# The graph layer of a four-layer graph network, laid out anew on shared accumulation banks

## The chip, the cores and the metric

The kernel runs on all 8 cores of one Trainium2 chip, each core with an eighth of the batch and no traffic between cores. The metric is the device time of the slowest core in microseconds (us); lower is better.

## The reference, cut to what matters

128 graphs of 128 nodes with 256 features, and one 128x128 boolean adjacency per graph, pass through three masked attention layers (4 heads of 64) and then one graph layer (8 heads of 32). Each layer ends in `layernorm(x + layer(x))`. The change touches the fourth layer:

```python
keep = ~adj[..., 0:1]
m = x @ map_w.T + map_b                      # 256 features, 8 heads of 32
n = m / max(norm of each head of m, 1e-8)
cos = n @ n.T * ~adj ; cos_adj = cos > 0.1   # per head, 128x128
q, k = m @ q_w.T + q_b, m @ k_w.T + k_b
p = softmax(where(adj, -1e10, q @ k.T / sqrt(32))) * keep
a = cos_adj * p                              # the gated probabilities
v = x @ gcn_map_w.T + gcn_map_b
out = relu((a @ v @ gcn_W.T) / (a.sum(-1) + 1))
x = layernorm(x + out)
```

## The kernel before, in words

A core has 16 graphs. They are taken two at a time (GB = 2), which is one **unit**; there are 8 units, four times two "streams" s = 0, 1. All data is fp32. Every projection splits both operands into a high and a low part and sums three products over two halves of the features, so one 128x512 result takes 12 matmuls with 256 columns each (`split_product`, L424 to L431). The three attention layers run on both streams in turn and are not changed, but for the last pass, beside which the first unit of the graph layer is started.

Each engine has a program of its own, with the order of the work written out by hand, and the engines meet at semaphores. TensorE's results land in 8 accumulation banks of 128x512, four per stream (`psum[s]`). ScalarE and VectorE read them; GpSimd works from the other memory only.

For one unit of the graph layer:

- TensorE transposes x (`graph_transpose_x`, four 128x128 transposes into one bank). ScalarE copies out the high part, VectorE forms the low part.
- TensorE projects m (`graph_project_m`), q and k (`project_t`) and the values (`graph_values`). VectorE adds the map bias (`graph_m`, L1203) and the value bias (`graph_v`, L1220), ScalarE adds those of q and k (`graph_q`, `graph_k`).
- The norms: ScalarE squares m, VectorE sums each head's squares (`head_squares`), ScalarE takes a logarithm and an exponential (`inverse_norms`, L952 and L954), GpSimd caps the result and multiplies (`normalised`, L385 and L389), TensorE transposes the rows (`transpose_m`), ScalarE copies them out (`m_out`).
- The scores: `pairs(t, s, half, p)` makes scores and cosines of two heads for both graphs, 16 small matmuls with 32 rows each (L682). For each head VectorE masks the scores and takes their maxima (`graph_maxima`, L1233), ScalarE exponentiates (`graph_exps`, L961), VectorE multiplies with the gate `cos > 0.1` (`gate`, L1243).
- `transpose_gates` (L691) transposes the gated probabilities, four full 128x128 transposes per pair of heads. VectorE and ScalarE copy them out, `gated_values` (L708, 32 matmuls) multiplies with the values, `transpose_out` (L719) turns the result, and VectorE scales it (`output_rows`), GpSimd adds x, and the layer norm follows.

Units overlap: a step of the loop projects unit `new`, scores unit `second` and finishes unit `third`. `pairs(new, 0, 0)` already runs at the end of the step that projected the unit. As the two streams have banks of their own, unit n's scores lie in the banks of its stream, and unit n+1's projections in the others.

Of the kernel before, what the change touches and what calls it, by code (L numbers as in the profile page):

```python
# [22 lines left out]
P = 128  # L23
# [10 lines left out]
def build(nc, x, adj, attn_w, attn_bo, gcn_w, gcn_cols, gcn_map_rows, gcn_tail, out):  # L34
# [13 lines left out]
    WM, WMQ, WMK, WG = range(4)  # L48
    RAW_MT, RAW_M, RAW_QT, RAW_KT = range(4)

    with ExitStack() as ctx:
# [16 lines left out]
        value_rows = sb("value_rows", [P, D])  # L68
# [6 lines left out]
        map_rows = sb("map_rows", [P, D])  # L75
# [21 lines left out]
        m_raw = per_stream("m_raw", [P, GF])  # L97
# [25 lines left out]
        gates_t = [[probs_t_all[:, s, half].rearrange("p (b h i) -> p b h i", b=GB, h=H) for half in range(2)]  # L123
                   for s in range(STREAMS)]
        probs_t = [gates_t[s][0] for s in range(STREAMS)]
# [6 lines left out]
        GT_BANK = ((0, 2), (0, 3))  # L132
        XT_BANK = (1, 0)
        HP = P // 2

        def gate_column(half, p, i):

            return (i % GB) * 2 + i // GB if (half, p) == (1, 1) else i
# [50 lines left out]
        m_psum, m_ready, sq_ready = sems("m_psum"), sems("m_ready"), sems("sq_ready")  # L189
        m_raw_ready, norm_cap_ready = sems("m_raw_ready"), sems("norm_cap_ready")  # L190
        mt_psum, ss_ready, ss_log_ready = sems("mt_psum"), sems("ss_ready"), sems("ss_log_ready")
        inv_norm_ready, n_ready = sems("inv_norm_ready"), sems("n_ready")

        pair_psum = [sems(f"pair{p}_psum") for p in range(2)]
        gate_ready = [sems(f"gate{b}_ready") for b in range(GB)]
        gt_psum = [sems(f"gt{b}_psum") for b in range(GB)]
        gt_ready = [sems(f"gt{b}_ready") for b in range(GB)]
        g_out_psum = sems("g_out_psum")
        out_t_ready = sems("out_t_ready")
        out_rows_psum = sems("out_rows_psum")  # L200
        scale_step = sems("scale_step")
        scaled_ready = sems("scaled_ready")
# [38 lines left out]
        def _(sp):  # L241
# [20 lines left out]
            def load_graph_weights():  # L262
# [5 lines left out]
                sp.dma_start(map_rows[:], gcn_map_rows).then_inc(graph_raw_loaded, 16)  # L268
# [36 lines left out]
        def _(pool):  # L305
            credit(pool, n_ready, norm_cap_ready)
# [74 lines left out]
            def normalised(t, s):  # L381


                pool.wait_ge(inv_norm_ready[s], t + FULL)
                pool.tensor_scalar(norm_cap[s][:], inv_norm[s][:], INV_NORM_MAX, 1.0, ALU.min, ALU.mult).then_inc(norm_cap_ready[s], 1)  # L385
                pool.wait_ge(norm_cap_ready[s], t + FULL)
                pool.wait_ge(m_raw_ready[s], t + FULL)
                pool.wait_ge(mt_psum[s], t + FREED)
                pool.tensor_tensor(n_rows[s][:].rearrange("p b (h d) -> p (b h) d", d=DK),  # L389
                                   m_raw[s][:].rearrange("p (h d) -> p h d", d=DK),  # L390
                                   norm_cap[s][:].unsqueeze(2).to_broadcast([P, GB * GH, DK]), ALU.mult).then_inc(n_ready[s], 1)

            def output_sum(t, s):

                pool.wait_ge(scaled_ready[s], t + FULL)
# [6 lines left out]
            normalised(*unit(0))  # L402
            norm_rows(LAST - 1, 1)
            norm_rows(LAST, 0)


            for step in range(UNITS + 3):
                new, second, third, fourth = (unit(step - lag) for lag in range(4))
                if new and new != unit(0):
                    normalised(*new)  # L410
                if fourth and fourth != unit(UNITS - 1):
                    norm_rows(ATTN_ITS + fourth[0], fourth[1])
                if second and second != unit(UNITS - 1):
                    output_sum(*second)
                if step == 0:

                    norm_rows(LAST, 1)
# [3 lines left out]
        def _(pe):  # L421
# [186 lines left out]
            def graph_transpose_x(t, s):  # L608

                wait_x(pe, ATTN_ITS + t, s)  # L610
                if (t, s) == unit(0):

                    pe.wait_ge(probs_ready[0][s], LAST + FULL)
                elif t == 0:

                    pe.wait_ge(y_ready[s], ATTN_ITS + FREED)
                else:

                    pe.wait_ge(gate_ready[0][s], t * 2 + FREED)
                transpose_rows(s, XT_BANK[(t, s) == unit(0)], x_rows[:, t, s]).then_inc(xt_psum[s], 1)  # L620

            def wait_xt(t, s):

                pe.wait_ge(xt_hi_ready[s], ATTN_ITS + t + FULL)
                pe.wait_ge(xt_lo_ready[s], ATTN_ITS + t + FULL)

            def graph_project_m(t, s):

                wait_xt(t, s)
                pe.wait_ge(gt_ready[1][s], t * 3 + FREED)  # L630
                project_rows(s, 3, xt[s], WM, g_part).then_inc(m_psum[s], 1)

# [6 lines left out]
            def graph_project_k(t, s):  # L639

                wait_xt(t, s)
                if (t, s) == unit(0):
                    pe.wait_ge(y_ready[s], ATTN_ITS + FREED)
# [780 lines left out]
```

## Time and profile before

| | |
|---|---|
| device time, three runs | 385.01, 387.11 and 421.9 us, median 387.11 us |
| profiled execution, span of the slowest core | 384.0 us (all cores 382.3 to 384.0) |
| what lies around the span, against the median | 3.1 us |
| TensorE busy | 351.0 us, 91% of the span |
| VectorE, ScalarE, GpSimd busy | 274.3 us, 259.2 us, 133.1 us |
| three attention layers | to about 220 us |
| last attention pass beside the first unit's preparation | 219.6 to 234.6 us |
| graph layer's steps and the end | 234.6 to 384.0 us |

A busy time is the sum of what the engine's instructions took. Matmuls overlap, so a busy TensorE says little by itself; the distance from the start of one block of matmuls to the start of the next is the better measure of what the block costs, and is used here.

### The profile page before, as it was taken

What the parts mean: (1) busy time and instruction counts of PE and PEld (TensorE: products, weight loads), DVE (VectorE), ACT (ScalarE), POOL (GpSimd) and SP (SyncE); (2) the same over time, 40 slices, a digit from 0 to 9 for tenths busy, and PEclk for the clock granted to TensorE, in tenths of its full rate; (3) what the DMA queues carried; (4) which work ended last, traced back from release to release, by engine and by line L of the source; (5) the groups of instructions that cost most, each with busy time, mean ns of one, the idle gap of its engine ahead of it and who ended that gap; (6) DMA issues with size and microseconds to landing.
All of it is one profiled execution on the core that took longest, in us unless ns stands there. A gap on an engine that the chain in (4) does not pass through costs nothing.

```text
span 384.0 us, 11380 instructions; the slowest of 8 cores (382.3 to 384.0 us)
## 1 busy us (share of the span) xinstructions
PE 351.0 (91%) x3964; PEld 319.8 (83%) x3964; DVE 274.3 (71%) x1312; ACT 259.2 (67%) x957; POOL 133.1 (35%) x195
## 2 busy tenths in 40 slices
PE   7799999999999999999999998889898989898862
PEld 6799999999999999999999997778776868777641
DVE  3567888776788877766776685767677686868863
ACT  1486776777777777686766765758576756667751
POOL 1244665444565554323352424102030312222121
PEclk9999999999999999999999999999999999999955
DMA  7810000040000006000000000000000000000002
GB/s 183 259 41 2 2 3 1 21 106 3 2 2 3 2 3 163 8 2 1 3 3 2 3 3 0 2 3 3 3 0 29 6 27 27 3 29 3 27 6 79
DMA packets 11960, 10.18 MB, mean 27 GB/s; under 512 B 2944, under 2 KB 11904, under 8 KB 11904
## 3 DMA queue, kind: packets, MB, share of 16 engines
q1 hardware_dynamic: 11904, 9.46, 8.8%
q8 instruction: 32, 0.52, 0.6%
q14 instruction: 24, 0.20, 0.2%
HBM read 7.36 MB, written 2.10 MB: 25 GB/s over the span
## 4 chain that ended last, share of the span: by engine, by line
PE 69%; DVE 10%; issue 7%; ACT 6%; POOL 5%; DMA 2%; SPq 0%; DVEq 0%; POOLq 0%; ACTq 0%
PE psum L431 43%; PE psum L463 7%; PE psum L530 6%; PE psum L507 6%; ACT probs_all L961 4%; DVE probs_all L1243 3%; PE psum L691 3%; DVE probs_all L1233 2%; DMA raw_w<-in_attn_w 2%; POOL y_sum L397 2%; POOL n_rows L389 2%; DVE scaled L1275 1%; DVE v_rows L1220 1%; PE psum L547 1%; PE psum L719 1%
## 5 line engine op out<-in xcount | busy, mean ns | idle before, releaser
L853 ACT ACTIVATE probs_all<-probs_all,neg_max 128x128 f32<-128x128 f32 x192 | 74.1, 390 | 1.6 <-DVE neg_max L1077 1.6
L961 ACT ACTIVATE probs_all<-probs_all,neg_max 128x128 f32<-128x128 f32 x128 | 49.7, 392 | 21.8 <-DVE neg_max L1233 21.8
L330 POOL TENSOR_TENSOR probs_all<-probs_all,rcp 128x512 f32<-128x512 f32 x24 | 25.0, 1040 | 92.5 <-DVE rcp L1087 92.5
L351 POOL TENSOR_SCALAR x_rows<-y_sum,neg_mean,rstd 128x256 f32<-128x256 f32 x62 | 38.9, 635 | 50.2 <-ACT rstd L879 50.2
L1077 DVE CUSTOM_DVE_ANT_0 probs_all<-psum,attn_mask 128x128 f32<-128x128 f32 x192 | 42.4, 285 | 0.0
L853 ACT ACTIVATION_READ_ACCUMULATOR probs_all<-probs_all,neg_max 128x1 f32 x192 | 36.3, 189 | 0.0
L870 ACT ACTIVATE ot_hi<-psum 128x512 fp32r<-128x512 f32 x24 | 14.3, 597 | 32.4 <-PE psum L530 32.4
L1233 DVE CUSTOM_DVE_ANT_0 probs_all<-psum,graph_mask 128x128 f32<-128x128 f32 x128 | 29.6, 286 | 8.4 <-PE psum L682 7.9
L1243 DVE SCALAR_TENSOR_TENSOR probs_all<-psum,probs_all 128x128 f32<-128x128 f32 x128 | 30.6, 286 | 6.0 <-ACT probs_all L961 5.7
L691 PE MATMUL psum<-ident,probs_all 128*128 128x128 f32 x128 | 21.9, 296 | 13.8 <-DVE probs_all L1243 13.4
L339 POOL TENSOR_TENSOR x_keep<-x_rows,bias_rows 128x512 f32<-128x512 f32 x24 | 31.1, 1297 | 5.2 <-DMA bias_rows<-in_attn_bo 3.6
L1096 DVE COPY probs_t_all<-psum 128x512 f32<-128x512 f32 x24 | 16.6, 691 | 22.7 <-PE psum L463 22.7
L397 POOL TENSOR_TENSOR y_sum<-scaled,x_rows 128x512 f32<-128x512 f32 x7 | 9.0, 1282 | 67.2 <-DVE scaled L1275 67.2
L691 PEld LDWEIGHTS psum<-ident,probs_all 128*128 128x128 f32 x128 | 14.0, 145 | 20.6 <-DVE probs_all L1243 19.6
L431 PE MATMUL psum<-xt_hi,w_hi 128*128 128x256 f32 x128 | 27.5, 296 | 0.7 <-DVE xt_lo L1065 0.6
L431 PE MATMUL psum<-xt_hi,g_hi 128*128 128x256 f32 x128 | 27.7, 298 | 0.0
L818 ACT ACTIVATE xt_hi<-psum 128x512 fp32r<-128x512 f32 x24 | 14.3, 597 | 19.1 <-PE psum L463 19.0
L507 PE MATMUL psum<-kt,qt 64*128 64x128 f32 x384 | 26.8, 279 | 0.0
L1087 DVE RECIPROCAL rcp<-row_sum 128x4 f32<-128x4 f32 x48 | 8.5, 177 | 25.1 <-ACT probs_all L853 25.1
L530 PE MATMUL psum<-probs_t_all,v_rows 128*64 128x128 f32 x384 | 26.3, 279 | 0.0
L431 PE MATMUL psum<-xt_lo,g_hi 128*128 128x256 f32 x128 | 25.8, 283 | 0.0
L431 PE MATMUL psum<-xt_lo,w_hi 128*128 128x256 f32 x128 | 25.7, 282 | 0.0
(125 smaller groups left out, 1053.7 us busy)
## 6 DMA issues: line engine op xcount, KB each, us to landing
x_rows<-in_x SPq DMA_DIRECT2D x8, 256.0 KB, 5.1
raw_w<-in_attn_w SPq DMA_DIRECT2D x2, 1024.0 KB, 7.6
out<-x_rows SPq DMA_DIRECT2D x8, 256.0 KB, 2.3
raw_w<-in_gcn_w SPq DMA_DIRECT2D x1, 1024.0 KB, 7.4
raw_w<-in_attn_w SPq DMA_DIRECT2D x2, 256.0 KB, 4.7
raw_w<-in_attn_w SPq DMA_DIRECT2D x1, 512.0 KB, 7.8
bias_rows<-in_attn_bo SPq DMA_DIRECT2D x3, 128.0 KB, 2.7
mask_words<-in_adj SPq DMA_DIRECT2D x8, 32.0 KB, 5.5
```

What stands on the lines that cost most here:

```text
L339: pool.tensor_tensor(x_keep[s][:].rearrange("p (b f) -> p b f", b=GB), x_rows[:, it % NT, s], bias_rows[:].unsqueeze(1).to_broadcast([P, G ...
L351: last = pool.tensor_scalar(x_rows[:, it % NT, s, b], y_sum[s][:, b * D:(b + 1) * D], neg_mean[s][:, b:b + 1], rstd[s][:, b:b + 1], ALU.ad ...
L431: last = pe.matmul(dst, left[a](c), right[b](c), start=(k == 0), stop=(k == n - 1))
L463: return pe.transpose(psum[s][:, bank + a, o * HP:(o + 1) * HP], rows[half], ident[half, half])
L507: last = pe.matmul(psum[s][:, SC0 + r, o:o + N], qt[s][rows, c, b * N:(b + 1) * N], kt[s][rows, c, b * N:(b + 1) * N], start=True, stop=True)
L530: last = pe.matmul(psum[s][r * DH:(r + 1) * DH, WK0, o:o + N], v_rows[s][:, v:v + DH], probs_t[s][:, r, c * GB + b, :], start=True, stop=True)
L691: last = pe.transpose(psum[s][:, GT_BANK[half][p], o:o + N], probs[s][:, p, i, :], ident[:])
L853: last = act.activation(probs[s][:, b, h, :], probs[s][:, b, h, :], ACT.Exp, scale=-1.0, bias=neg_max[s][:, b * H + h:b * H + h + 1], accu ...
L961: last = act.activation(probs[s][:, p, i, :], probs[s][:, p, i, :], ACT.Exp, scale=-1.0, bias=neg_max[s][:, p * 4 + i:p * 4 + i + 1], accu ...
L1077: last = dve.tensor_tensor_reduce(probs[s][:, r, h, :], psum[s][:, SC0 + r, h * N:(h + 1) * N], attn_mask[:, it % NT, s, h % GB], 1.0, FAR ...
L1233: last = dve.tensor_tensor_reduce(probs[s][:, p, i, :], psum[s][:, 2 * p + q, b * N:(b + 1) * N], graph_mask[:, t, s, b], 1.0, FAR, ALU.ad ...
L1243: last = dve.scalar_tensor_tensor(probs[s][:, p, i, :], psum[s][:, 2 * p + q, o:o + N], THRESHOLD, probs[s][:, p, i, :], ALU.is_gt, ALU.mu ...
```

## The change

The graph layer's code is written anew on all engines.

- **Banks.** `psum[0]` becomes WORK for both streams: banks 0 and 1 hold the transposed x, then map and value rows, then q and k; banks 2 and 3 hold the transposed normalised rows, the transposed gates, and the output. `psum[1]` becomes SCORE for both streams: bank r holds scores and cosines of head r of the current half. Tiles in the other memory go by u % 2.
- **Projections.** m and the values come from one product with 512 columns for each graph, `graph_map_value(u, b)`: 12 matmuls of 512 columns in place of 24 of 256. VectorE adds both biases in one instruction for each graph (`map_value_rows`).
- **Squares** move from ScalarE to GpSimd, and GpSimd's multiplication to normalised rows is two instructions of 256 elements.
- **Transposes** of x and of the gates are made of 64-row halves (`transpose_half`, two for each 128x128), and are copied out of two banks at once.
- **Scores.** `job(u, half, p)` makes the same 16 matmuls as `pairs`, and waits for the gates of the two heads whose banks it takes. Gates are transposed once for each half, eight 128x128 together.
- **Order.** All four programs are reordered; a unit's products for scores begin only in the step after its projection.

```diff
+            def graph_map_value(u, b):
+                s = u % 2
+                pe.wait_ge(g_xt_hi_ready, u + 1)
+                pe.wait_ge(g_xt_lo_ready, u + 1)
...
+                split_product(
+                    WORK[:, b, :],
+                    [lambda c, v=v: v[:, c, b * N:(b + 1) * N] for v in xt[s]],
+                    [lambda c, w=w: w[:, WM:WG + 1, c, :] for w in g_part]).then_inc(g_mv_psum, 1)
...
+            def transpose_n(u):
+                s = u % 2
+                pe.wait_ge(n_rows_ready, u + 1)
...
+            def job(u, half, p):
...
+                if (half, p) == (0, 0):
+                    pe.wait_ge(g_q_ready, u + 1)
+                    pe.wait_ge(g_k_ready, u + 1)
+                    pe.wait_ge(g_n_ready, u + 1)
+                if (u, half) == (0, 0):
+                    pe.wait_ge(y_ready[1], LAST + FULL)
+                else:
+                    pe.wait_ge(job_gate, 4 * (2 * u + half) - 2 + 2 * p)
...
 # TensorE, the loop
+            for step in range(1, UNITS + 2):
+                new, cur, old = step, step - 1, step - 2
+                    graph_transpose_x(new)
+                    job(cur, 0, 0)
+                    job(cur, 0, 1)
+                    transpose_gates(old, 1)
+                    graph_map_value(new, 0)
+                    gated_values(old)
+                    job(cur, 1, 0)
+                    graph_map_value(new, 1)
+                    transpose_out(old)
+                    job(cur, 1, 1)
+                    transpose_gates(cur, 0)
+                    graph_project_q(new)
+                    graph_project_k(new)
+                    transpose_n(new)
 # ScalarE, the loop
+                    graph_xt_hi(new)
+                    graph_exps(cur, 0, 0)
+                    gates_high(old, 1)
+                    graph_exps(cur, 0, 1)
+                    graph_exps(cur, 0, 2)
+                    out_copy(old)
+                    graph_exps(cur, 0, 3)
+                    graph_exps(cur, 1, 0)
+                    graph_exps(cur, 1, 1)
+                    gates_high(cur, 0)
+                    graph_exps(cur, 1, 2)
+                    graph_q(new)
+                    graph_exps(cur, 1, 3)
+                    inverse_norms(new)
+                    graph_k(new)
+                    graph_n(new)
+                    rstd_of(ATTN_ITS + old // STREAMS, old % STREAMS)
 # VectorE, the loop
+                    graph_xt_lo(new)
+                    job_maxima(cur, 0, 0)
+                    job_maxima(cur, 0, 1)
+                    gates_low(old, 1)
+                    job_maxima(cur, 0, 2)
+                    job_maxima(cur, 0, 3)
+                    job_gates(cur, 0, 0)
+                    map_value_rows(new, 0)
+                    job_gates(cur, 0, 1)
+                    output_scale(old)
+                    job_gates(cur, 0, 2)
+                    job_maxima(cur, 1, 0)
+                    job_maxima(cur, 1, 1)
+                    job_gates(cur, 0, 3)
+                    map_value_rows(new, 1)
+                    output_rows(old)
+                    job_maxima(cur, 1, 2)
+                    job_maxima(cur, 1, 3)
+                    gates_low(cur, 0)
+                    job_gates(cur, 1, 0)
+                    job_gates(cur, 1, 1)
+                    head_squares(new)
+                    job_gates(cur, 1, 2)
+                    statistics(ATTN_ITS + old // STREAMS, old % STREAMS)
+                    job_gates(cur, 1, 3)
 # GpSimd, the loop
+                    norm_rows(ATTN_ITS + older // STREAMS, older % STREAMS)
+                    squares(new)
+                    output_sum(old)
+                    normalised(new)
```

## Rows read from the trace of the kernel before

**Rows 1.** Window of 18 us in the steady steps: TensorE, weight loads, VectorE, ScalarE, GpSimd, clock.

```profile
286.00:304.00 18.00, 15.84 (x184) 13.66 (x182) 13.49 (x79) 12.21 (x50) 3.86 (x6) 1.00 0.05 16
```

**Rows 2.** Timeline of TensorE in one steady step: start, us, what, count.

```profile
288.30 0.71 PE L682 MATMUL psum<-kt,qt 32*128 32x128 f32 x8
...
293.62 0.66 PE L691 MATMUL psum<-ident,probs_all 128*128 128x128 f32 x4 [0.78 <-DVE probs_all L1243]
294.03 0.49 PE L431 MATMUL psum<-xt_hi,g_hi 128*128 128x256 f32 x2
...
298.28 0.49 PE L431 MATMUL psum<-xt_hi,g_hi 128*128 128x256 f32 x2
...
301.24 0.46 PE L463 MATMUL psum<-ident,n_rows 64*128 64x64 f32 x8 [0.19 <-POOL n_rows L389]
301.64 0.50 PE L431 MATMUL psum<-g_hi,xt_hi 128*128 128x256 f32 x2
...
303.25 0.71 PE L682 MATMUL psum<-kt,qt 32*128 32x128 f32 x8
...
304.34 1.38 PE L691 MATMUL psum<-ident,probs_all 128*128 128x128 f32 x8
305.56 0.60 PE L439 MATMUL psum<-ident,x_rows 128*128 128x128 f32 x4
306.10 0.71 PE L682 MATMUL psum<-kt,qt 32*128 32x128 f32 x8
```

**Rows 3.** Timeline of TensorE in the attention layers, transposes by halves.

```profile
108.07 0.46 PE L463 MATMUL psum<-ident,x_rows 64*128 64x64 f32 x8
...
219.61 0.71 PE L463 MATMUL psum<-ident,probs_all 64*128 64x64 f32 x16
...
220.25 0.66 PE L439 MATMUL psum<-ident,x_rows 128*128 128x128 f32 x4
```

**Rows 4.** Timeline of ScalarE: copies, exponentials and the norms' logarithm.

```profile
108.63 0.60 ACT L818 ACTIVATE xt_hi<-psum 128x512 fp32r<-128x512 f32 x1 [0.74 <-PE psum L463]
...
299.06 0.30 ACT L952 ACTIVATE log_sq<-head_sq,floor_col 128x16 f32<-128x16 f32 x1
...
300.08 0.84 ACT L934 ACTIVATE qt<-psum,fused_b 128x256 f32<-128x256 f32 x2 [0.48 <-PE psum L431]
300.81 0.40 ACT L961 ACTIVATE probs_all<-probs_all,neg_max 128x128 f32<-128x128 f32 x1
...
301.58 0.39 ACT L961 ACTIVATE probs_all<-probs_all,neg_max 128x128 f32<-128x128 f32 x1
```

**Rows 5.** Timeline of GpSimd: the two instructions of `normalised`.

```profile
299.69 0.27 POOL L385 TENSOR_SCALAR norm_cap<-inv_norm 128x16 f32<-128x16 f32 x1 [1.35 <-ACT inv_norm L954]
300.05 1.05 POOL L389 TENSOR_TENSOR n_rows<-m_raw,norm_cap 128x512 f32<-128x512 f32 x1
```

**Rows 6.** Timeline of VectorE: a gate, a maximum, a copy.

```profile
293.05 0.29 DVE L1243 SCALAR_TENSOR_TENSOR probs_all<-psum,probs_all 128x128 f32<-128x128 f32 x1 [0.26 <-ACT probs_all L961]
...
294.11 0.28 DVE L1233 CUSTOM_DVE_ANT_0 probs_all<-psum,graph_mask 128x128 f32<-128x128 f32 x1
...
294.32 0.69 DVE L1252 COPY probs_t_all<-psum 128x512 f32<-128x512 f32 x1
```

**Rows 7.** Core 4: TensorE's pause, and windows around it (granted clock third from last).

```profile
238.94 0.48 PE L431 MATMUL psum<-g_hi,xt_hi 128*128 128x256 f32 x2 [0.98 <-ACT xt_hi L811]
```

```profile
239.50:240.00 0.50, 0.50 (x5) 0.50 (x4) 0.18 (x2) 0.28 (x1) 0.00 (x0) 0.50 0.00 0
242.50:243.00 0.50, 0.50 (x5) 0.50 (x3) 0.25 (x4) 0.22 (x1) 0.00 (x0) 0.63 0.00 0
```

**Rows 8.** Core 2 in the end of the kernel.

```profile
366.81 1.22 PE L682 MATMUL psum<-kt,qt 32*128 32x128 f32 x8 [0.69 <-ACT probs_t_all L973]
...
375.44 0.60 ACT L981 ACTIVATE out_t<-psum 128x512 f32<-128x512 f32 x1 [1.35 <-PE psum L708]
...
376.10 1.12 PE L719 MATMUL psum<-ident,out_t 128*128 128x128 f32 x4 [0.77 <-ACT out_t L981]
```

More of the change, by code:

```diff
@@ L401, in _ @@
             normalise(LAST, 1)
-            normalised(*unit(0))
             norm_rows(LAST - 1, 1)
+            squares(0)
             norm_rows(LAST, 0)
[L407 to L415, printed above, removed]
+            normalised(0)
+            for step in range(1, UNITS + 3):
+                new, old, older = step, step - 2, step - 3
+                if 0 <= older < UNITS - 1:
+                    norm_rows(ATTN_ITS + older // STREAMS, older % STREAMS)
+                if new < UNITS:
+                    squares(new)
+                if 0 <= old < UNITS - 1:
+                    output_sum(old)
+                if new < UNITS:
+                    normalised(new)
+                if step == 1:
                     norm_rows(LAST, 1)
@@ new lines, in job @@
+            def job(u, half, p):
+                s = u % 2
+                if (half, p) == (0, 0):
[4 more added lines that the diff above has]
+                    pe.wait_ge(y_ready[1], LAST + FULL)
+                else:
+                    pe.wait_ge(job_gate, 4 * (2 * u + half) - 2 + 2 * p)
+                for left, right, o in ((qt, kt, 0), (m_rows, m_rows, GB * N)):
+                    for b in range(GB):
+                        nodes = slice(b * N, (b + 1) * N)
+                        for r in (2 * p, 2 * p + 1):
+                            rows = slice(r * DK, (r + 1) * DK)
+                            last = pe.matmul(SCORE[:, r, o + b * N:o + (b + 1) * N], left[s][rows, half, nodes],
+                                             right[s][rows, half, nodes], start=True, stop=True)
+                last.then_inc(job_psum, 1)
@@ new lines, in gated_values @@
+            def gated_values(u):
+                s = u % 2
+                pe.wait_ge(gates_low_ready, 2 * u + 2)
+                pe.wait_ge(gates_high_ready, 2 * u + 2)
+                for half in range(DC):
+                    for b in range(GB):
+                        o = (half * GB + b) * N
+                        for r in range(4):
+                            v = (4 * half + r) * DK
+                            last = pe.matmul(WORK[r * DK:(r + 1) * DK, 2, o:o + N], map_value[s][:, b, 1, v:v + DK],
+                                             gates_t[s][half][:, b * 4 + r, :], start=True, stop=True)
+                last.then_inc(g_out_psum, 1)
@@ L1260, in output_scale, with gates_low @@
+            def gates_low(u, half):
+                dve.wait_ge(gates_psum, 2 * u + half + 1)
+                dve.tensor_copy(halves(flat_gates[u % 2][half])[:, 0], WORK[:, 2, :].rearrange("p (g i) -> p g i", i=HP)) \
+                   .then_inc(gates_low_ready, 1)
+            def output_scale(u):
+                t, s = unit(u)
+                dve.wait_ge(job_gate, 8 * u + 8)
                 dve.tensor_tensor(total[s][:], gate_sum[s][:].rearrange("p b h -> p (b h)"),
[L1261 removed]
```

617 lines of the change are left out of this document (270 added, 347 removed).

## The prediction

> **What bounds the kernel now.** I read the windows first: in a steady stretch of 18 us TensorE is busy 15.8, VectorE 13.5 and ScalarE 12.2, at the full granted clock of 1.00 [rows 1]. So no other engine can hide TensorE's losses for long. The timeline of TensorE shows the period: the same `pairs` block starts at 288.30 and 306.10, so a step takes 17.80 us [rows 2], six times over. I add up its blocks from start to start [rows 2]: four `pairs` at 1.09 (303.25 to 304.34) are 4.4; four projections at 1.61 (301.64 to 303.25) are at most 6.4, really some 6.3; gate transposes 4 x 0.41 (293.62 to 294.03) 1.6; the normalised rows 0.40; x 0.54; the output the same; `gated_values` about 1.3. That is 15.1 us. The other 2.7 are pauses shorter than 1 us each, mostly for a gate, as the mark of 0.78 shows. TensorE sets the step, with the loop of maxima, exponentials and gates close behind.
>
> **TensorE's work after.** `job` is `pairs` under another name: 4.4. Projections of q and k stay, 3.1. Map and values are 12 matmuls of 512 columns. The nearest row is 12 of 256 in 1.61 [rows 2]: twice that is the upper bound, 3.2, if nothing is saved by having fewer. If the first-block surplus (some 0.1) and the cost that doesn't grow with columns are saved once, it is 2.7; I take 2.8, since the 256-column products run at 0.12 us each against 0.107 for 256 columns at 2.4 GHz. The Trainium skill ("TensorE: Matmul & The Clock Gate", Back-to-back issue gap) puts the fixed part of a warm matmul at only about 2.5 ns. By that the merge would save just 0.03 us of column time; by the rows it saves 0.15 and a block start. Neither sum decides anything here. Sixteen half transposes take 0.64 (219.61 to 220.25) [rows 3], against 0.82 for eight full ones, and two such blocks make 1.3 in place of 1.6. Eight halves of x take 0.3 to 0.4 against 0.54 [rows 2, 3]. Sum: 4.4 + 3.1 + 2.8 + 1.3 + 1.3 + 0.4 + 0.5 + 0.35 = 14.1 us, 1.0 less than before. VectorE and ScalarE do about what they did (squares, 0.5 us, leave ScalarE for GpSimd, which has time). If TensorE had no more pauses than now, the step would be 16.8.
>
> **Where the new wait is.** `transpose_n(new)` stands last in TensorE's step, right behind q and k, and nothing is queued there to cover it. It needs the normalised rows, and `inverse_norms` is queued on ScalarE behind `graph_q(new)` and `graph_exps(cur, 1, 3)`. Counted from the start of q on TensorE:
> - q on TensorE to its copy on ScalarE: 298.28 to 300.08 = 1.80 [rows 2, 4];
> - the copy of q: 0.73; two exponentials (one head, two graphs): 300.81 to 301.58 = 0.77 [rows 4];
> - logarithm and exponential to GpSimd: 299.06 to 299.69 = 0.63 [rows 4, 5];
> - cap 0.36, multiplication to TensorE's start 300.05 to 301.24 = 1.19, and 0.1 for making it two instructions [rows 2, 5]; bounds 0 and 0.3.
>
> Together 5.6 us (5.4 to 5.8). q and k keep TensorE busy for 3.1 of them. **So TensorE stands for 2.5 us in every step.** After it come 0.4 of transposes, then 0.3 of x, and then the second wait: ScalarE reaches the copy of the transposed rows 0.56 after their start (108.07 to 108.63), and TensorE goes on 0.66 after the copy's start (375.44 to 376.10) [rows 3, 4, 8]. That is 1.22 us from `transpose_n` to `job(0,0)`, 0.5 of it a pause. Before, `transpose_m` was followed by a projection and `pairs`, which covered it.
>
> **One step, walked through** from `transpose_n` at 0, each wait taken where the programs' order puts it: job(0,0) 1.22; job(0,1) 2.3; gate transposes of the old unit 3.4; map and value of graph 0 at 4.0; gated values 5.4. job(1,0) waits for the second gate on VectorE, whose queue is: two maxima from 2.8 (a head is 2 x 0.21), the copy of old gates at 4.15 (behind TensorE's transposes; its row says 0.69, of which I count 0.6 before the next instruction starts), two maxima, a gate, the bias addition of the same size, the gate at 6.65 [rows 6]; with 0.57 from a gate to TensorE (293.05 to 293.62) [rows 2, 6] it starts at 7.2, a pause of 0.5. Then map and value of graph 1 at 8.3, output 9.7, job(1,1) 10.2, gate transposes 11.3, q 11.9, k 13.5, end 15.0, and `transpose_n` 11.9 + 5.6 = **17.5**. So with the clock held the step is 17.5 against 17.8: the 1.0 us of saved work turns into waiting. The lower bound is 15.1, if the normalised rows came in time; the upper, with 0.1 more for each of six handoffs, 18.1.
>
> **The ends of the layer.** In the preparation beside the last attention pass the same blocks in the new order end in `transpose_n(0)` at about 236.3. The first step has no old unit but the same chain, and by the same walk takes 16.2, so `transpose_n(1)` starts at 252.5. Before it started 53.4 us (three steps of 17.80) ahead of 301.24 [rows 2], at 247.8, since `pairs` of unit 0 had already run. That costs 4.7. Six steps give back 6 x 0.3 = 1.8. The drain, walked the same way to the last store, is 28.5 us from the last `transpose_n` against 29.4: minus 0.9. Sum with the clock held: +2.0, a span of 386.0.
>
> **The clock.** On core 4 TensorE ran small 32-row products and transposes and then stood 0.98 us; half a microsecond into the next products the granted clock was at the lower level (1.2 GHz of 2.4), and rose again only at about 242.7, some 3.2 us later [rows 7]. Two more of the eight cores show the same there. In the steady steps, where no pause reaches 0.8, no core fell. In the end of the kernel, after several pauses of 0.3 to 0.8 between small products, the clock fell at 366 and stayed low to the end [rows 8]. In the changed step, TensorE stands 2.5 us, does 0.7 of transposes, stands 0.5, and then has only small products and transposes until map and value at 4.0: a weaker stretch than core 4's. I expect the clock to fall in nearly every step on every core. The price by rows: at the lower level eight small products take 1.22 instead of 0.71 [rows 2, 8], and any block takes up to twice its time, so a low stretch of 3.2 us loses 1.6 of TensorE's work. The wait of 0.5 at job(1,0) takes in some of it, as VectorE's queue is late as well when the products are. I take 1.3 a step; bounds 0 (no fall) and 3.0 (it stays low twice as long). Seven steps: +9.1. The drain, low for longer: +1.5. **Span 386.0 + 9.1 + 1.5 = 396.6**, 12.6 over 384.0; added to the median of 387.1 it is **399.7 us**.
>
> **Rivals.**
> - *The clock holds.* For it: core 2 had the same pause of 1 us near 238 without falling. Then the sum is 387.1 + 2.0 = 389.1, no measurable change. It decides from the point where the pause of 2.5 us isn't enough to lower the clock.
> - *The clock stays low for two stretches a step,* since what follows a fall is small products, and in the drain of before these didn't raise it. 387.1 + 2.0 + 7 x 3.0 = 410.
> - *The normalised rows are in time* (the other side): ScalarE runs ahead, because the exponentials of head 3 and q's copy find their inputs earlier, and GpSimd's work hides behind k. Then the step is TensorE's, 15.1 with one pause: seven steps at 2.4 less than 17.5, the clock held: 389.1 - 16.8 = 372. Against it: ScalarE's copy of q can't start before q is made, and 5.6 against 3.1 us leaves no room. A part of it, 16.5 a step, would give 382.
>
> **Chances.** Forecast 0.53; clock holds 0.24; two stretches 0.16; rows in time 0.07. A measurement of this kernel tells 2% (7.7 us) from nothing. Faster by over 2% only in the last case, 0.05. Within 2% are the clock held, the rest of the last case, and a small part of the forecast: 0.26. Slower 0.69. The range goes from 386.5, below the clock-held case, to 409, which takes in part of the two-stretch case.
>
> **What would show it.** After: a pause of about 2.5 us on TensorE ahead of `transpose_n`, ended by GpSimd's normalised rows, in each step; one of 0.5 ahead of `job(0,0)`, ended by ScalarE's copy; a step of 18.5 to 19.5; the granted clock at 0.8 to 0.9 over a step. A granted clock of 1.00 in the steady steps shows the clock part wrong. A pause under 1 us ahead of `transpose_n` shows the chain wrong. `transpose_n(1)` well before 252 would show the walk of the preparation wrong.

## The result, and the profile after

The changed kernel takes **428.05 us** (median of 4 runs, 426.27 to 430.78) against 386.06 for the kernel before in the same session (three runs, 385.01 to 387.11). The ratio is 1.110, 95% interval 1.105 to 1.115: slower by 11%, where 399.7 (386.5 to 409) had been forecast. In this and in the later sessions some runs, such as that of 421.9 us of the kernel before, had one die at a lower clock through the whole program; the times and ratios in the text and the table leave them out, and only the trace of e4 comes from such a run.

The head of the profile page, of the slowest core (1):

```profile
span 424.5 us, 11343 instructions; the slowest of 8 cores (419.9 to 424.5 us)
...
PE 373.3 (88%) x4028; PEld 334.4 (79%) x4028; DVE 271.6 (64%) x1312; ACT 255.5 (60%) x941; POOL 142.3 (34%) x211
...
PEclk9999999999999999999999895857668696866655
```

The span grew by 40.5 us (384.0 to 424.5). From the 23rd slice on, about 230 us in, the granted clock drops to 5 to 8 tenths and comes back, over and over. Before, it dropped only in the last two slices. TensorE is busy for longer although it has less to do: that is the clock, not the work.

Next the windows of core 1 from one start of `transpose_n` to the next (columns: stretch, length, then busy time of TensorE, weight loads, VectorE, ScalarE, GpSimd, then granted clock). They answer to [rows 1], a steady step of before, with 17.80 at 1.00:

```profile
237.82:253.98 16.16, 11.81 (x133) 9.78 (x132) 11.10 (x73) 10.87 (x43) 2.55 (x5) 0.98 0.00 1
253.98:277.73 23.75, 19.22 (x184) 15.80 (x185) 13.06 (x78) 11.59 (x45) 4.99 (x9) 0.72 0.00 1
...
324.90:346.87 21.97, 17.80 (x184) 14.73 (x185) 12.97 (x78) 11.59 (x45) 5.00 (x9) 0.77 0.04 14
...
369.45:394.55 25.10, 20.94 (x185) 17.33 (x186) 13.27 (x78) 11.59 (x45) 4.99 (x9) 0.66 0.04 12
```

The first step keeps its clock (0.98) and takes 16.16 us; 16.2 was forecast. The six that follow take 140.57 together, 23.43 on average. VectorE and ScalarE are busy for 13.1 and 11.6 in each of them, whatever the clock. The difference to before is in three places: `transpose_n(1)` starts at 253.98 instead of 247.8 (+6.1), the six steps take 140.6 instead of 106.8 (+33.8), and from the last `transpose_n` to the end it is 29.95 instead of 29.4 (+0.5).

TensorE's timeline around `transpose_n(1)` (start, duration, instruction, count, and in brackets the pause ahead with what ended it) answers to [rows 2, 3]:

```profile
245.11 0.73 PE L439 MATMUL psum<-g_hi,xt_hi 128*128 128x512 f32 x2
...
246.71 0.71 PE L694 MATMUL psum<-kt,qt 32*128 32x128 f32 x8
...
247.81 0.71 PE L471 MATMUL psum<-ident,probs_all 64*128 64x64 f32 x16
248.45 0.51 PE L439 MATMUL psum<-xt_hi,g_hi 128*128 128x256 f32 x2
...
253.98 0.69 PE L471 MATMUL psum<-ident,n_rows 64*128 64x64 f32 x8 [2.39 <-POOL n_rows L392]
254.46 0.64 PE L471 MATMUL psum<-ident,x_rows 64*128 64x64 f32 x8
255.56 1.23 PE L694 MATMUL psum<-kt,qt 32*128 32x128 f32 x8 [0.46 <-ACT m_rows L966]
...
259.64 1.22 PE L439 MATMUL psum<-g_hi,xt_hi 128*128 128x512 f32 x2
...
265.82 0.71 PE L694 MATMUL psum<-kt,qt 32*128 32x128 f32 x8 [1.67 <-DVE probs_all L1249]
```

- The pause ahead of `transpose_n` is there, 2.39 us, ended by GpSimd's normalised rows. It is 2.39 to 2.42 on every core ahead of units 1 to 7. From q (248.45) it is 5.53 us, against 5.6 forecast.
- Six products of 512 columns take 1.60 (245.11 to 246.71), so twelve take 3.2: the upper bound of the forecast, not the 2.8 it took. Sixteen half transposes take 0.64, as in [rows 3].
- Behind the pause a block of eight small products takes 1.23 instead of 0.71, as in [rows 8].
- `job(1,0)` at 265.82 waits 1.67 us for a gate; 0.5 was forecast. At the full clock this pause is 1.30 (e1, e4), and 0.48 with a third tile (f3).

The granted clock (third number from the end) by half microseconds in the same step answers to [rows 7]:

```profile
253.00:253.50 0.50, 0.00 (x0) 0.00 (x0) 0.00 (x0) 0.02 (x1) 0.50 (x2) 0.99 0.00 0
253.50:254.00 0.50, 0.02 (x2) 0.02 (x2) 0.00 (x0) 0.00 (x0) 0.50 (x2) 0.50 0.00 0
...
263.00:263.50 0.50, 0.50 (x16) 0.47 (x12) 0.00 (x0) 0.00 (x0) 0.00 (x0) 0.50 0.00 0
263.50:264.00 0.50, 0.50 (x20) 0.36 (x12) 0.00 (x0) 0.00 (x0) 0.00 (x0) 0.77 0.00 0
...
267.00:267.50 0.50, 0.50 (x2) 0.40 (x3) 0.47 (x5) 0.00 (x0) 0.00 (x0) 0.64 0.00 0
...
270.50:271.00 0.50, 0.50 (x9) 0.50 (x10) 0.35 (x1) 0.00 (x0) 0.50 (x1) 0.94 0.00 0
```

In this step the clock falls to its lower level while TensorE stands, two microseconds into the pause, and stays there for 10 us, although TensorE is busy for 8.84 of the 9.30 us from 254.00. It rises at about 263.7, falls again at 267.2 behind the pause ahead of `job(1,0)`, and rises at 270.5. That is 13 us of low clock in one step. With two levels (1.00 and 0.50) the mean says the same: 2 x (1 - 0.72) x 23.75 = 13.3. Forecast: 3.2.

VectorE's timeline shows why `job(1,0)` waits so long:

```profile
261.41 0.29 DVE L1249 SCALAR_TENSOR_TENSOR probs_all<-psum,probs_all 128x128 f32<-128x128 f32 x1
...
264.66 0.69 DVE L1213 TENSOR_TENSOR map_value<-psum,row_bias 128x512 f32<-128x512 f32 x1 [2.95 <-PE psum L726]
265.26 0.28 DVE L1249 SCALAR_TENSOR_TENSOR probs_all<-psum,probs_all 128x128 f32<-128x128 f32 x1
```

L1213 is `map_value_rows(new, 0)`. It waits not for its own products (L439) but for the gated products of the old unit (L726): there are two `map_value` tiles, the new unit's is that of the old one, and `gated_values(old)` still reads it. The gates that `job(1,0)` needs are queued behind it.

### The profile page after: what moved, and what is told of

Same layout as the page of the kernel before. It is cut to its first block, busy times and chain, and to the rows that moved or that the text cites. A ratio compares the mean times of both kernels' runs of the same rounds, so it can differ in the third digit from the quotient of the medians.

```text
span 424.5 us, 11343 instructions; the slowest of 8 cores (419.9 to 424.5 us)
## 1 busy us (share of the span) xinstructions
PE 373.3 (88%) x4028; PEld 334.4 (79%) x4028; DVE 271.6 (64%) x1312; ACT 255.5 (60%) x941; POOL 142.3 (34%) x211
## 4 chain that ended last, share of the span: by engine, by line
PE 58%; issue 26%; POOL 6%; DVE 4%; ACT 3%; DMA 2%; SPq 0%; DVEq 0%; POOLq 0%; ACTq 0%
PE psum L439 34%; PE psum L471 7%; PE psum L538 6%; PE psum L515 5%; PE psum L694 2%; POOL n_rows L392 2%; POOL y_sum L403 2%; DMA raw_w<-in_attn_w 2%; POOL square L380 1%; ACT m_rows L966 1%; PE psum L726 1%; PE psum L555 1%; POOL x_rows L344 1%; DVE probs_all L1249 1%; DVE probs_all L1238 1%
## 5 line engine op out<-in xcount | busy, mean ns | idle before, releaser
L694 PE MATMUL psum<-kt,qt 32*128 32x128 f32 x256 | 29.9, 379 | 13.8 <-DVE probs_all L1249 9.8
L1238 DVE CUSTOM_DVE_ANT_0 probs_all<-psum,graph_mask 128x128 f32<-128x128 f32 x128 | 29.4, 287 | 17.9 <-PE psum L694 17.9
L694 PEld LDWEIGHTS psum<-kt,qt 32*128 32x128 f32 x256 | 23.8, 254 | 20.5 <-DVE probs_all L1249 13.6
L380 POOL TENSOR_TENSOR square<-map_value 128x512 f32<-128x512 f32 x8 | 8.3, 1039 | 89.9 <-DVE map_value L1213 89.9
L471 PE MATMUL psum<-ident,probs_all 64*128 64x64 f32 x640 | 31.5, 247 | 4.4 <-DVE probs_all L1249 3.5
L471 PEld LDWEIGHTS psum<-ident,probs_all 64*128 64x128 f32 x640 | 26.7, 158 | 7.7 <-DVE probs_all L1249 3.6
L1096 DVE COPY probs_t_all<-psum 128x512 f32<-128x512 f32 x24 | 16.6, 691 | 23.0 <-PE psum L471 23.0
L439 PE MATMUL psum<-xt_hi,w_hi 128*128 128x256 f32 x128 | 27.5, 296 | 0.7 <-DVE xt_lo L1065 0.6
L439 PE MATMUL psum<-xt_hi,g_hi 128*128 128x256 f32 x128 | 27.8, 299 | 0.0
L694 PE MATMUL psum<-m_rows 32*128 32x128 f32 x256 | 26.8, 342 | 0.0
L439 PE MATMUL psum<-xt_lo,g_hi 128*128 128x256 f32 x128 | 25.9, 284 | 0.0
```

The costliest lines, as they stand in the source:

```text
L439: last = pe.matmul(dst, left[a](c), right[b](c), start=(k == 0), stop=(k == n - 1))
L471: return pe.transpose(psum[s][:, bank + a, o * HP:(o + 1) * HP], rows[half], ident[half, half])
L694: last = pe.matmul(SCORE[:, r, o + b * N:o + (b + 1) * N], left[s][rows, half, nodes], right[s][rows, half, nodes], start=True, stop=True)
L1238: last = dve.tensor_tensor_reduce(job_probs[half][:, b, r], SCORE[:, r, b * N:(b + 1) * N], graph_mask[:, t, s, b], 1.0, FAR, ALU.add, ALU ...
```

## The experiments

All kernels and the kernel before ran on one chip within each session. The kernel before took 386.06, 385.6, 387.2 and 386.0 us in the four sessions (result; e1 to e4; f1 to f4; g1 and g2), so a difference between sessions can be off by 1 to 2 us. "Clock" is the range of the cores' means over these runs; a step is from one `transpose_n` to the next at a granted clock of 1.00 where one was shown.

| kernel | us | ratio, 95% | clock | step at 1.00 |
|---|---|---|---|---|
| before | 385 to 388 | 1 | .972-.985 | 17.80 |
| changed | 428.05 | 1.110 [1.105, 1.115] | .865-.889 | none |
| e1 | 402.2 | 1.043 [1.038, 1.048] | .942-.966 | 17.99 |
| e2 | 413.9 | 1.074 [1.069, 1.079] | .932-.952 | 18.89 |
| e3 | 427.5, one run | none | .881-.911 | 19.88 (core 7) |
| e4 | 397.0, one run | none | .918-.958 | 16.24 |
| f1 | 413.6 | 1.067 [1.062, 1.073] | .875-.920 | none |
| f2 | 396.4 | 1.023 [1.019, 1.028] | .962-.980 | 18.18 |
| f3 | 382.5 | 0.990 [0.986, 0.993] | .934-.979 | 15.40 |
| f4 | 381.2 | 0.985 [0.981, 0.990] | .944-.980 | 15.41 |
| g1 | 402.7 | 1.043 [1.040, 1.045] | .978-.986 | 19.80 |
| g2 | 381.1 | 0.986 [0.982, 0.989] | .945-.984 | 15.41 |

**e1: the pause filled.** Eighteen full-array products (128x128 weights, 256 columns) that nobody reads, between k and `transpose_n`, into a score bank that is free then (`filler` is such a block of products with its wait).

```
                     graph_project_k(new)
+                    filler(new % 2, 8 * cur + 5, 3)
                     transpose_n(new)
```

> The changed kernel with 18 more full-array products (256 columns each, about 2.1 us at the full clock) on TensorE between q and k and the transposes of the normalised rows, in each of the seven steps; their result is overwritten and no other engine sees them. The pause of 2.40 us shrinks to about 0.3, and nothing on the chain of handoffs moves. Theory (the pause lowers the clock, and the lowered clock is what costs): across 48 steps of the changed kernel a step takes about 17.4 us plus 0.45 for each us at the lower level, so steps fall from 23.4 to 17.3 to 17.8, the granted clock in them is above 0.95, and the time falls by 35 to 42 us to 386 to 393. Rival 1 (the handoffs and in-order queues make the step, the clock is a by-product): no change, 428. Rival 2 (half transposes and 512-column products with small products lower the clock by themselves): the clock still falls in the light stretch, steps of 21 to 23 us, 410 to 425.

402.2 us, 26 less than the changed kernel, though it does more. Core 3, first the timeline of TensorE, then the windows of two steps:

```profile
277.23 0.46 PE L471 MATMUL psum<-ident,n_rows 64*128 64x64 f32 x8 [0.27 <-POOL n_rows L392]
...
278.58 0.71 PE L694 MATMUL psum<-kt,qt 32*128 32x128 f32 x8 [0.64 <-ACT m_rows L977]
...
284.83 0.71 PE L694 MATMUL psum<-kt,qt 32*128 32x128 f32 x8 [1.30 <-DVE probs_all L1260]
```

```profile
277.23:296.75 19.52, 17.31 (x203) 14.74 (x204) 12.97 (x78) 11.48 (x45) 5.02 (x9) 0.91 0.04 15
334.28:352.27 17.99, 15.79 (x202) 13.68 (x203) 12.87 (x78) 11.49 (x45) 5.00 (x9) 1.00 0.05 16
```

The chain is the same (5.53 from q at 271.70 to `transpose_n`), the standing is gone and so is most of the low clock. A step at the full clock is 17.99: this is the changed kernel's step without the clock, forecast at 17.5. Every other step still takes 19.52 at 0.91: on core 3 the clock falls at 286.3, behind the pause of 1.30 at `job(1,0)`. That, and a step at the full clock above the expected 17.3 to 17.8, is why the time missed the expected 386 to 393.

**e2: work behind the pause instead.** The pause stays; twelve full-array products come between the transposes of x and `job(0,0)`.

```
+                if 0 < cur < UNITS:
+                    filler(cur % 2, 8 * (cur - 1) + 5, 2)
                 if cur < UNITS:
                     job(cur, 0, 0)
```

> The changed kernel with 12 more full-array products (1.4 us at the full clock) in each step, but behind the pause: after the transposes of x, ahead of the first products for scores. The pause of 2.40 us stays. Theory (the pause lowers the clock, and small products behind it keep it low): the clock falls all the same, the products delay the scores by about 0.9 to 2.3 us, and the low time of about 13 us a step shrinks to 7 to 10, so steps of 21 to 23 us, 412 to 428. Rival 1 (more work anywhere keeps the clock up): low time under 3 us a step, 395 to 400. Rival 2 (how long the clock stays low doesn't hang on what follows): low time as before, steps of 24.5 to 26, 435 to 445.

413.9 us: faster by 14 than the changed kernel with twelve more products in each step, and within the expected 412 to 428. A typical step of core 3:

```profile
295.95:316.37 20.42, 16.71 (x197) 14.42 (x197) 12.96 (x78) 11.48 (x45) 5.01 (x9) 0.92 0.04 14
```

```profile
297.00:298.00 1.00, 1.00 (x7) 1.00 (x6) 0.01 (x1) 0.93 (x4) 0.35 (x1) 0.50 0.00 0
...
300.00:301.00 1.00, 1.00 (x26) 1.00 (x25) 0.07 (x1) 0.00 (x0) 0.00 (x0) 0.89 0.47 162
```

The pause is still 2.40 and the clock still falls, here at 296.8, which is 0.9 us after TensorE starts again, but it is back after 3.3 us (2 x 0.08 x 20.42; 7 to 10 had been expected), the length of core 4's stretch in [rows 7], where full products also came at once. So more products alone don't keep the clock up; in this kernel full products behind the pause shorten its low stretch.

**e3: the pause alone, in the kernel before.** Two more GpSimd multiplications into a spare tile ahead of the normalised rows.

```
+                for i in range(2):
+                    pool.wait_ge(spare_done, (t * STREAMS + s) * 2 + i)
+                    pool.tensor_tensor(spare[:]..., m_raw[s][:]..., norm_cap[s][:]..., ALU.mult).then_inc(spare_done, 1)
                 pool.tensor_tensor(n_rows[s][:]...
```

> The kernel before with two more GpSimd multiplications (1.05 us each, into a spare tile) ahead of the normalised rows of each unit, so that TensorE stands about 2.2 us longer ahead of their transposes. Chain of waits alone: 17.8 + 2.1 = 19.9 us a step, granted clock 1.00, 386.6 + 7 x 2.1 = 401. Theory (a pause of over 2 us lowers the clock in any order of the work): the clock falls in most steps, for 3 to 7 us since a projection follows the transposes there, which adds 1 to 3 us a step: 406 to 422.

427.5 us, from one run, higher than any of the expectations and as slow as the changed kernel. Core 1:

```profile
297.77 0.69 PE L470 MATMUL psum<-ident,n_rows 64*128 64x64 f32 x8 [2.31 <-POOL n_rows L396]
298.40 0.79 PE L438 MATMUL psum<-g_hi,xt_hi 128*128 128x256 f32 x2
...
301.25 1.23 PE L689 MATMUL psum<-kt,qt 32*128 32x128 f32 x8
...
308.02 0.79 PE L438 MATMUL psum<-g_hi,xt_hi 128*128 128x256 f32 x2
```

```profile
232.71:251.57 18.86, 14.20 (x144) 12.79 (x145) 10.97 (x68) 11.11 (x42) 7.01 (x13) 1.00 0.00 1
297.77:321.64 23.87, 20.92 (x176) 18.72 (x177) 13.31 (x78) 12.06 (x47) 5.90 (x9) 0.71 0.04 12
```

A pause of 2.3 us in each step of a kernel whose steady steps have none over 0.8 gives the changed kernel's steps: 23.9 us at 0.71. Twelve full-array products of 256 columns follow the pause here (298.40 to 301.25), then small work to 308.02, then a block of twelve again. The clock is at the lower level through all of it and rises at 310.8 only. Not every pause does it: on core 7 two steps with the same pause (2.31 and 2.32 us) took 19.88 and 19.85 us at 1.00 and 0.99, so a step of this kernel with the clock held is 19.9 us, as the chain of waits alone says.

**g1: e3 with its pause filled** (run later, beside its own runs of before). Eighteen full-array products into the bank that the transposes write next:

```
                 pe.wait_ge(k_ready[s], ATTN_ITS + t + FULL)
+                for _ in range(3):
+                    split_product(psum[s][:, 1, 0:GB * N], ...)
                 pe.wait_ge(n_ready[s], t + FULL)
```

> The kernel before with the pause of e3 (two more GpSimd multiplications ahead of the normalised rows, which makes TensorE stand 2.3 us ahead of the transposes of the normalised rows in each step) and, inside that pause, eighteen full-array products of 256 columns into the bank that these transposes write next, overwritten by them. The products use nothing that another instruction waits for, so the chain of dependences is that of e3 unchanged. If the lower clock after a pause makes most of e3's loss (my theory), this run should come out near the price of the chain alone: eight steps at 18.9 us instead of 17.8, some 395 us, 30 less than e3, with the granted clock at 1.00 in the steady steps. If e3's loss were the wait itself, or the lower clock came from the products and not from standing, it would stay at 420 to 430. If the extra products themselves load the chip enough to slow the clock in another way, the granted clock would stay under 0.95 although the pause is under 0.5 us.

402.7 us, with the clock at 1.00 from 252 to 371 us:

```profile
272.08:291.89 19.81, 17.88 (x195) 15.60 (x194) 13.13 (x78) 11.74 (x45) 4.73 (x6) 1.00 0.01 2
...
252.28:371.10 118.82, 107.23 (x1166) 93.55 (x1166) 78.89 (x468) 71.97 (x278) 33.03 (x43) 1.00 0.03 11
```

The steady steps are at 1.00 on all eight cores. The expectation of 395 missed: the step is 19.80 instead of 18.9. 18.86 was the first step, which has no third unit; e3's own steps at the full clock were 19.88 and 19.85. The dependences of e3 are all still there and cost at most 16.6 us (402.65 less 386.02); the other 25 of e3's 42 us were the clock. As in e1 against the changed kernel, the two kernels differ in idle products alone.

**e4: the chain started earlier.** q ahead of `job(1,1)` on TensorE, its copy and the norms ahead of the gates' copy and the last exponentials on ScalarE, `head_squares` ahead of the last maxima on VectorE. TensorE's part:

```
+                if new < UNITS:
+                    graph_project_q(new)
                 if cur < UNITS:
                     job(cur, 1, 1)
                     transpose_gates(cur, 0)
                 if new < UNITS:
-                    graph_project_q(new)
                     graph_project_k(new)
```

> The changed kernel reordered so that the chain to the normalised rows starts earlier: TensorE projects q ahead of the last pair of score products, ScalarE takes q and the norms ahead of the old gates and the last two heads, VectorE sums the squares ahead of the last maxima; k stays last and covers the chain. Theory (the pause is the cause): the pause of 2.40 us ahead of the transposes falls under 0.5, another of about 1.3 us appears between them and the first score products (ScalarE copies k late); a step takes 15.7 to 17, the clock stays up in most steps: 372 to 388. Rival (clock falls at the 1.3 us pause, as on three cores of the kernel before): 395 to 405. Rival (work, not waits): 420 or more.

397.0, from one run: above the expected 372 to 388, and where the rival of a fall at a pause of 1.3 us had put it. `transpose_n` no longer waits, and a step at the full clock is 16.24. But pauses of 1.0 ahead of the transposes of x (ended by ScalarE's copy of k) and of 1.3 ahead of `job(1,0)` remain, and the clock still falls in about half of the steps (17.7 at 0.90, 20.9 at 0.75).

**f1, f3: a third `map_value` tile**, in the changed kernel (f1) and in e4 (f3).

```
-        map_value = per_stream("map_value", [P, GB, 2, D])
+        map_value = [sb(f"map_value{i}", [P, GB, 2, D]) for i in range(3)]
...
-                if u > 1:
-                    dve.wait_ge(g_out_psum, u - 1)
+                if u > 2:
+                    dve.wait_ge(g_out_psum, u - 2)
```

> The changed kernel with three tiles for map and value rows in place of two, and nothing else. In the changed kernel VectorE's bias addition for a new unit waits for the old unit's gated products, which still read the tile, and the gates behind it in VectorE's queue wait too, which is read as the cause of TensorE's pause of 1.30 us ahead of job(1,0) (0.5 was forecast). Theory: that pause shrinks to about 0.5, a step gets 0.8 us shorter or more (2 where the products run at the lower clock), the pause of 2.40 us and the falls of the clock stay: 412 to 423. Rival (the pause at job(1,0) comes from the maxima and exponentials): no change, 428.

> The reordered kernel (q and the norms earlier) with three tiles for map and value rows. In the reordered kernel a step at the full clock took 16.24 us with pauses of 1.02 and 1.30. Theory: the second pause falls to 0.5 or less, steps at the full clock take 15.3 to 15.6, the falls become rarer: 370 to 382. Rival (the pause of 1.02 alone is enough to lower the clock in most steps): 385 to 395.

f1: 413.6, as expected, so the third tile alone gives back 14 us (16 when each is set against the kernel before of its own session). The pause of 2.40 stays, and on core 3 a step is 20.50 at 0.75: 10.2 us of low clock, the first stretch without the second. (On core 0 half of the steps are 19.7 at 0.83, with 6.7 us of it.)

```profile
274.55:295.05 20.50, 17.64 (x185) 14.81 (x186) 12.96 (x78) 11.59 (x45) 5.00 (x9) 0.75 0.05 15
```

f3: 382.5, faster than the kernel before by 1%, and just above the expected 370 to 382. Windows of one step at full clock, e4 (core 0) and then f3 (core 0):

```profile
275.04:291.28 16.24, 13.77 (x185) 11.68 (x185) 12.96 (x79) 11.50 (x46) 5.03 (x8) 1.00 0.06 19
```

```profile
270.54:285.94 15.40, 13.76 (x185) 11.68 (x184) 12.86 (x79) 11.47 (x46) 5.04 (x8) 1.00 0.06 20
```

TensorE's work is the same, 13.76, and the step is shorter by 0.84, as much as the pause ahead of `job(1,0)` shrinks (1.30 to 0.48). That is the price of the missing tile at full clock. The pause of 1.0 ahead of the transposes of x is still there, and the clock falls in 23 of the eight cores' 48 steady steps (16.5 to 18.0 us).

**f2: every pause filled**, in the changed kernel with its two tiles: eighteen products ahead of `transpose_n`, six ahead of `job(0,0)`, six behind the gated products.

> The changed kernel with idle full-array products in three places: 18 in the pause ahead of the transposed normalised rows, 6 ahead of job(0,0), 6 behind the gated products, ahead of job(1,0). Their results are overwritten. Theory (only the clock separates 23.4 from 17.4 us a step): the granted clock stays at 1.00 in nearly all steps, each step takes 17.6 to 18.2, span 385 to 391, time 387 to 393, so 1% either way of the kernel before. Rival (something else in the changed kernel costs as well): clock 1.00 and steps over 19 us, over 398.

396.4 us, 3 above the expected range, though the steps are as expected: from the second step on the clock holds at 1.00 on all eight cores, and the steady steps are 18.2 us. `job(1,0)` starts no earlier than in e1, since the tile is still missing, but TensorE stands only 0.40 us ahead of it, and the falls that e1 had in every other step are gone. Core 3, four steps with 0.28 left of the pause ahead of `transpose_n`:

```profile
275.00:348.00 73.00, 70.32 (x869) 61.08 (x864) 52.08 (x314) 45.97 (x180) 20.25 (x33) 1.00 0.05 16
```

**f4: f3 with six idle products** ahead of the transposes of x, where the last pause of 1.0 is.

> As the run with three tiles and the new order, with 6 idle full-array products in the pause of 1.02 us ahead of the transposes of x. Theory: no pause over 0.5 us is left, the clock stays at 1.00, steps of 15.3 to 15.8, 370 to 378. Rival (small products and transposes by themselves lower the clock, pauses or not): falls stay in a third of the steps, 380 or more.

381.2 us, the fastest kernel along with g2; against f3's 382.5 the intervals overlap. The steps are as expected: on all eight cores each of the 48 steady steps takes 15.3 to 15.4 us at 1.00, where f3 had 23 falls, and the two kernels differ in the six products alone. Core 0, from `transpose_n(1)` to the last:

```profile
252.74:345.09 92.35, 88.08 (x1142) 74.73 (x1142) 77.12 (x469) 68.78 (x271) 30.21 (x48) 1.00 0.05 16
```

The time missed the expected 370 to 378 all the same, because the clock falls behind the last `transpose_n`, where nothing is filled: from there to the end the slowest core (4) takes 31.3 us at 0.54, core 0 takes 27.0 at 0.73.

**g2: the handover reordered**, in f4: the last attention output's high and low parts ahead of q's copy and a statistic.

```
+            ot_hi(LAST, 1)
             graph_q(0)
             rstd_of(LAST, 0)
-            ot_hi(LAST, 1)
...
+            ot_lo(LAST, 1)
             statistics(LAST, 0)
-            ot_lo(LAST, 1)
```

> f4 (q early, three tiles, idle products) with the handover from the attention layer reordered: the high part of the last attention output ahead of q's copy and a statistic on ScalarE, its low part ahead of a statistic on VectorE. It should take 1.5 to 2.5 us out of the wait of 2.7 us that TensorE has at 231.7 on the low part, so transposes of the normalised rows of unit 0 start 1 to 2 us earlier and the time falls from 381.2 to about 379.5. If head squares and the norms of unit 0 end the same wait anyway, only that wait moves to the transposes and the time stays at 381.

381.1: nothing in the time, but not for the reason expected. On core 0 `transpose_n(0)` starts 2.5 us earlier (236.45 instead of 238.95), and then the first step takes 16.40 instead of 13.79:

```profile
236.45 0.46 PE L471 MATMUL psum<-ident,n_rows 64*128 64x64 f32 x8 [1.28 <-POOL n_rows L392]
```

```profile
236.45:252.85 16.40, 14.55 (x132) 12.12 (x132) 9.65 (x62) 8.68 (x36) 2.50 (x4) 0.79 0.00 1
```

The wait moved to a place ahead of small transposes, as a pause of 1.28 us, followed by one of 0.65. At 239.1 the clock fell, and 2.6 us went back. Five of the eight cores have such a first step (16.3 to 16.4), the other three one of 14.9 at 0.89.

## Why the prediction was right or wrong

The direction was right, and so was the chain of waits; the size was wrong by a factor of three (42 us more, where 12.6 had been forecast), outside the range. By its own steps:

- **The pause ahead of `transpose_n`: right.** 2.40 us against 2.5, ended by the engine named. TensorE's work of 14.1 us is near what it was busy for in a step at the full clock, 13.76 (f3).
- **The first step: its length right, its start late.** 16.16 against 16.2, but `transpose_n(0)` started at 237.8 instead of 236.3, +1.5 us. TensorE waits 2.71 us in the preparation for `ot_lo(LAST, 1)`, whose high part has q's copy and a statistic ahead of it on ScalarE; I hadn't walked that queue. Most of the 1.5 is the clock again: on core 1 it fell in this wait, and from the end of the wait to `transpose_n(0)` it took 4.31 us, where core 0, with the clock at 1.00, took 3.02.
- **Map and values: wrong by 0.4.** The twelve products take 3.2 us, not 2.8: of two bounds I took the one with a saving. The Trainium skill ("TensorE: Matmul & The Clock Gate", Back-to-back issue gap) puts the fixed part of a warm matmul at about 2.5 ns, so that halving the count saves next to nothing. The trace agrees on that: six of 512 columns take 1.60, where twelve of 256 took 1.61 [rows 2]. It doesn't agree on the size: by the section's formula an estimate for six of 512 columns is 1.3 us, and the measured 1.60 is what counts.
- **The step with the clock held: 17.99 (e1) against 17.5.** `job(1,0)` starts 7.60 behind `transpose_n` instead of 7.2, and the rest of the step is 10.39 against 10.3. In the walk I put the bias addition into VectorE's queue by its duration and didn't ask what it waits for. It waits for the old unit's gated products to leave the tile, at 0.84 us a step (e4 against f3).
- **The price of the clock: the step that failed.** I took one low stretch of 3.2 us a step and 1.3 us for it; bounds 0 and 3.0. There are 13 us of low clock in an average step (21.97 at 0.77 to 25.10 at 0.66), and the step is 23.43 where e1's is 17.99: **5.4 us**, beyond the upper bound. Over six steps this is 33 of the 40.5 us. Against the forecast span of 396.6 that is six steps of 23.43 for 18.8, +27.8; the preparation +1.5; the first step kept its clock, for which 1.3 had been set down, -1.3; the drain as forecast, 29.95 for 30.0. Together 28.0, and the spans differ by 27.9.
- **Where the 3.2 came from.** It was the length of the stretch on core 4, [rows 7]. There full-array products of 256 columns followed the pause. Here 5 us of small products and transposes follow (254.0 to 259.6 in the trace). I named that difference, used it to make the fall more likely, and didn't use it for how long it lasts. e2 puts full products there, and the stretch is 3.3 us (e3 has them too and stays low for 13, so they are not the whole reason). The second stretch, which the rival of two stretches had, does come, but behind the pause at `job(1,0)` that the missing tile makes; f1 takes both away. That rival was nearest, and its 410 was too low for the same reason.
- **Each low microsecond costs 0.42** (5.44 over 13.0), not quite a half. I put this down to the waits: VectorE and ScalarE are busy for 13.1 and 11.6 us in a step at either level, so the pause at `job(1,0)` and the wait for the chain don't stretch with the clock. The Trainium skill ("TensorE: Matmul & The Clock Gate", HAM oscillation — how this bites in real kernels) describes a loop whose waits let the clock fall in each turn, and reckons the loss as half of the low time. The trace agrees up to what the waits absorb.

What is shown: that TensorE's standing at these places costs most of the loss by way of the clock, with the dependences unchanged. Filling the long pause alone gives back 26 us (e1 against the changed kernel) and 25 (g1 against e3); filling all three gives back 32 of the 42 us (f2). Twelve products elsewhere give 14 and leave the falls (e2), and moving the chain forward takes the pause away without any idle product (e4, f3). The tile costs 14 in the changed kernel (f1). At 0.84 a step, some 6 of these are its wait; that the rest is clock is read from f1's missing second stretch.

What is not shown: which pause lowers the clock and which doesn't, and what sets the length of a low stretch. In the changed kernel the clock fell in the pause of 2.40 us or within 3 us behind it, in every steady step on all eight cores, but the longer one in the preparation left it at 1.00 on five cores, and core 7 of e3 held it through two pauses of 2.3. In e3 full-array products stand right behind the pause too, twelve of 256 columns, and the clock stayed low for 13 us all the same; and in the changed kernel one step is at 0.66 and another at 0.77 with the same program.

## What to carry to other kernels

A pause of TensorE can have two prices, its length and what the lower clock takes from the work behind it; in the changed kernel the second was the greater (5.4 us a step, behind pauses of 2.4 and 1.3). So put work that is due anyway between an engine's last input and its wait, start the chain earlier (e4, f3), and where there is none, try idle full-array products in the pause. For each instruction walked in a queue ask what it waits for beyond its operands, the tile it overwrites above all.

## What the runs showed that I had not expected

- The clock can fall during the pause and not only behind it: 0.99 at 253.00 to 253.50, 0.50 from 253.50, with TensorE standing until 253.98. In e2 it fell 0.9 us behind the pause.
- A longer pause did less. In the preparation of the changed kernel TensorE stands 2.71 us on every core. On core 1 the clock fell at 233.0 and rose at 236.2, on core 3 it fell in the pause too, on core 7 behind it, and on the other five it stayed at 1.00. The first products behind the pause, core 1 and then core 0:

```profile
233.51 0.77 PE L439 MATMUL psum<-w_hi,ot_hi 128*128 128x256 f32 x2 [2.71 <-DVE ot_lo L1102]
```

```profile
234.19 0.48 PE L439 MATMUL psum<-w_hi,ot_hi 128*128 128x256 f32 x2 [2.71 <-DVE ot_lo L1102]
```

- The clock stayed low for 10 us with TensorE busy for 8.84 of 9.30 us, on small products, transposes, six products of 512 columns and the gated products. In e3 it stayed low for 13 us with TensorE busy throughout.
- Idle work made the kernel faster: eighteen products in the pause took 428.1 to 402.2, twelve behind it to 413.9. Six in a pause of 1.0 us took the falls of f3 from 23 of 48 steps to none (f4).
- A wait taken out of the preparation came back as low clock (g2): 2.5 us earlier, 2.6 us longer.
